# GpSimd subtractions in pieces of 256 columns, one-hot tables with the pairs innermost, logits with x stationary

### What does this kernel compute?

```python
def _L0_ffn_ref(x, Wg, bg, W1, b1, W2, b2):
    gate_logits = jnp.einsum('bsd,de->bse', x, Wg) + bg
    gate_probs = jax.nn.softmax(gate_logits, axis=-1)
    topk_probs, topk_idx = jax.lax.top_k(gate_probs, TOP_K)      # TOP_K = 2
    topk_probs = topk_probs / jnp.sum(topk_probs, axis=-1, keepdims=True)
    onehot = jax.nn.one_hot(topk_idx, NUM_EXPERTS, dtype=x.dtype)
    weights = jnp.einsum('bske,bsk->bse', onehot, topk_probs)
    h = jnp.einsum('bsd,edf->bsef', x, W1) + b1
    h = jax.nn.gelu(h, approximate=False)
    y = jnp.einsum('bsef,efd->bsed', h, W2) + b2
    return jnp.einsum('bsed,bse->bsd', y, weights)

x = x + jnp.tanh(g_xattn[0]) * _L0_xattn_ref(_layernorm(x), ctx_1024, ...)
x = x + jnp.tanh(g_ffn[0]) * _L0_ffn_ref(_layernorm(x), ...)
x = x + jnp.tanh(g_xattn[1]) * _L1_xattn_ref(_layernorm(x), ctx_1024, ...)
x = x + jnp.tanh(g_ffn[1]) * _L1_ffn_ref(_layernorm(x), ...)
```

### Which lines change?

- `w2_lo` and `x_lo` on GpSimd: each subtraction over 1024 columns becomes four over 256; those who wait for it count four times as far.
- The addition of epsilon to the variances goes from GpSimd to VectorE.
- The logits: the transposed x is the stationary operand and the gate weights (8 columns) the moving one, so that they come out by token; the copy of the logits by expert and the products that turned them back are gone.
- The one-hot tables are laid out [element, 8 pairs of (choice, tile)] and not [pair, element]; `iota_lo`, `iota_hi` and `token` are held spread out to match, and TensorE reads the tables with a stride of 8 elements.
- The conversion of `lohi` is two operations, which also sort it by group.
- The four operations that make the weights `topw` go from the end of the stage into the experts' stage, ahead of its loop on VectorE.

```diff
@@ -738 +738 @@
...
         NG = T // GT
+        W2_PARTS = 4
         g_o = 5 * WW
...
         xT_g = view(region_b, g_o + 4 * GT * D, [2, 2, C, 2 * P])
-        logits_T = wkv1_early[0:E, 0].rearrange("p a b n -> p a (b n)")
         w_o = WW
@@ -764 +764 @@
...
         c_o = i_o + NCOL + 6 * T
-        iota_lo = view(work, c_o, [P], F16)
-        iota_hi = view(work, c_o + 64, [NH], F16)
-        token = view(work, c_o + 64 + NH // 2, [T], F16)
-        h_o = c_o + 64 + NH // 2 + T // 2
-        oh_lo = view(work, h_o, [2, 2, GT, P], F16)
-        oh_hi = view(work, h_o + 2 * GT * P, [2, 2, GT, NH], F16)
+        PER_G = 2 * GT
+        iota_lo = wkv1_early[:, 0, 0].rearrange("p s n -> p (s n)").bitcast(F16).rearrange("p (n q) -> p n q", q=PER_G)
+        iota_hi = wkv1_early[:, 0, 1].rearrange("p s n -> p (s n)").bitcast(F16)[:, 0:NH * PER_G].rearrange("p (n q) -> p n q", q=PER_G)
+        token = view(work, c_o, [NG, 2, GT], F16)
+        h_o = c_o + T
+        oh_lo = view(work, h_o, [2, P, PER_G], F16)
+        oh_hi = view(work, h_o + 2 * GT * P, [2, NH, PER_G], F16)
         p_o = h_o + 2 * GT * (P + NH)
...
         lohi_i = view(work, p_o + 2 * T, [2, 2 * T], I32)
-        lohi = view(work, p_o + 6 * T, [2, 2, T], F16)
+        lohi = view(work, p_o + 6 * T, [2, NG, 2, GT], F16)
         t_o = p_o + 8 * T
@@ -869 +870 @@
...
                 act.wait_ge(s_w2[1], 16 * 3)
-            wait(act, s_wlo, q - 1)
+            wait(act, s_wlo, W2_PARTS * (q - 1))
             nc.scalar.activation(piece_b16[:, q, 0, :], w2_raw(q), ACT.Copy, scale=WS).then_inc(s_whi, 1)
...
             pool.wait_ge(s_whi, 2 * q + 2)
-            nc.gpsimd.tensor_tensor(piece_b16[:, q, 1, :], w2_raw(q), piece_b16[:, q, 0, :],
-                                    ALU.subtract).then_inc(s_wlo, 1)
+            for k in range(W2_PARTS):
+                cols = slice(k * Q2 // W2_PARTS, (k + 1) * Q2 // W2_PARTS)
+                nc.gpsimd.tensor_tensor(piece_b16[:, q, 1, cols], w2_raw(q)[:, cols], piece_b16[:, q, 0, cols],
+                                        ALU.subtract).then_inc(s_wlo, 1)
         pGX = banks[:, 0:2, :].rearrange("p a (c n) -> p a c n", c=C)
@@ -904 +907 @@
...
                     for g in range(NG):
-                        sp.wait_ge(s_xl, g + 1)
+                        sp.wait_ge(s_xl, GT * (g + 1))
                         sp.wait_ge(s_xh, g + 1)
@@ -923 +926 @@
...
                                             pattern=[[1, P]], channel_multiplier=-1).then_inc(s_gc, 1)
-                    nc.gpsimd.iota(iota_lo, pattern=[[1, P]], base=0, channel_multiplier=0,
+                    nc.gpsimd.iota(iota_lo, pattern=[[1, P], [0, PER_G]], base=0, channel_multiplier=0,
...
-                    nc.gpsimd.iota(iota_hi, pattern=[[1, NH]], base=0, channel_multiplier=0,
+                    nc.gpsimd.iota(iota_hi, pattern=[[1, NH], [0, PER_G]], base=0, channel_multiplier=0,
...
-                    nc.gpsimd.iota(token, pattern=[[P, T]], base=-T * P // 2, channel_multiplier=1,
+                    nc.gpsimd.iota(token, pattern=[[GT * P, NG], [0, 2], [P, GT]], base=-T * P // 2, channel_multiplier=1,
...
                     nc.gpsimd.memset(ones_t, 1.0).then_inc(s_gc, 1)
-                    def reciprocal_roots(k, g0, g1):
-                        cols = slice(GT * g0, GT * g1)
-                        n = GT * (g1 - g0)
-                        pool.wait_ge(s_ag, GT * g1)
-                        nc.gpsimd.tensor_tensor(rs_all[:, 1, cols], mv_all[:, cols, 1], eps.to_broadcast([P, n]), ALU.add).then_inc(s_rs, 1)
-                        pool.wait_ge(s_rs, 2 * k + 1)
-                        nc.gpsimd.tensor_tensor(rs_all[:, 0, cols], rs_all[:, 1, cols], minus_half.to_broadcast([P, n]), ALU.pow).then_inc(s_rs, 1)
+                    def reciprocal_roots(g):
+                        cols = slice(GT * g, GT * (g + 1))
+                        pool.wait_ge(s_ve, g + 1)
+                        nc.gpsimd.tensor_tensor(rs_all[:, 0, cols], rs_all[:, 1, cols], minus_half.to_broadcast([P, GT]),
+                                                ALU.pow).then_inc(s_rs, 1)
                     def x_lo(g):
...
                         wait(pool, s_st[g % 2], 16 * (g // 2))
-                        nc.gpsimd.tensor_tensor(xs_g[:, g % 2, :, 1, :], xn_g[:, g % 2], xs_g[:, g % 2, :, 0, :],
-                                                ALU.subtract).then_inc(s_xl, 1)
-                    reciprocal_roots(0, 0, 1)
+                        for j in range(GT):
+                            nc.gpsimd.tensor_tensor(xs_g[:, g % 2, j, 1, :], xn_g[:, g % 2, j], xs_g[:, g % 2, j, 0, :],
+                                                    ALU.subtract).then_inc(s_xl, 1)
+                    reciprocal_roots(0)
                     for g in range(NG):
                         if g + 1 < NG:
-                            reciprocal_roots(g + 1, g + 1, g + 2)
+                            reciprocal_roots(g + 1)
                         x_lo(g)
@@ -958 +960 @@
...
                     nc.scalar.copy(b1_cols[:].rearrange("p e f -> p (e f)"), pB1).then_inc(s_b1, 1)
-                    def logits_copy(g, par):
-                        act.wait_ge(s_lt, g + 1)
-                        nc.scalar.copy(logits_T[:, par], banks[0:E, 3 + par, :]).then_inc(s_lc, 1)
                     def step(g, par, h):
@@ -970 +967 @@
...
                             act.wait_ge(s_tx, 2 * g + (pair + 1))
-                            wait(act, s_lt, g - 1)
+                            wait(act, s_lg, g - 1)
                             nc.scalar.copy(xT_g[:, par, pair], pGX[:, pair]).then_inc(s_tc, 1)
-                        if not isinstance(g, int) or g > 0:
-                            logits_copy(g - 1, 1 - par)
                     pairs(act, NG, step)
-                    logits_copy(NG - 1, 1)
                     for q in range(N2):
@@ -998 +992 @@
...
                             product(g - 1, 1 - par)
-                        if not isinstance(g, int):
-                            back(g - 2, par)
                     def product(g, par):
...
                             pe.wait_ge(s_tc, 2 * g + (pair + 1))
-                            for c in range(C):
-                                last = nc.tensor.matmul(banks[0:E, 3 + par, pair * 2 * P:(pair + 1) * 2 * P], wg[:, c, :],
-                                                        xT_g[:, par, pair, c, :], start=(c == 0), stop=(c == C - 1))
-                        last.then_inc(s_lt, 1)
-                    def back(g, par):
-                        pe.wait_ge(s_lc, g + 1)
-                        for j in range(GT):
-                            last = nc.tensor.matmul(banks[:, 2, bass.ds(g * (GT * E) + j * E, E)],
-                                                    logits_T[:, par, j * P:(j + 1) * P], ident[0:E, 0:E],
-                                                    start=True, stop=True)
+                            for j in range(2):
+                                at = bass.ds(g * (GT * E) + (2 * pair + j) * E, E)
+                                for c in range(C):
+                                    last = nc.tensor.matmul(banks[:, 2, at], xT_g[:, par, pair, c, j * P:(j + 1) * P],
+                                                            wg[:, c, :], start=(c == 0), stop=(c == C - 1))
                         last.then_inc(s_lg, 1)
...
                     product(NG - 1, 1)
-                    back(NG - 2, 0)
-                    back(NG - 1, 1)
                     pe.wait_ge(s_se, 2)
@@ -1035 +1016 @@
...
                             for j in range(GT):
-                                last = nc.tensor.matmul(pSlot, oh_lo[:, par, k, j, :], oh_hi[:, par, k, j, :],
+                                last = nc.tensor.matmul(pSlot, oh_lo[:, par, :, k * GT + j], oh_hi[:, par, :, k * GT + j],
                                                         start=first and k == 0 and j == 0,
@@ -1055 +1036 @@
...
                             nc.vector.bn_aggr(mv_all[:, t, :], stats[:, t, :]).then_inc(s_ag, 1)
+                        cols = slice(GT * g, GT * (g + 1))
+                        dve.wait_ge(s_ag, GT * (g + 1))
+                        nc.vector.tensor_scalar(rs_all[:, 1, cols], mv_all[:, cols, 1], EPS, None, ALU.add).then_inc(s_ve, 1)
                     def group_xn(g):
-                        wait(dve, s_xl, g - 1)
+                        wait(dve, s_xl, GT * (g - 1))
                         wait(dve, s_tx, 2 * (g - 1))
                         wait(dve, s_xh, g - 1)
-                        dve.wait_ge(s_rs, 2 * g + 2)
+                        dve.wait_ge(s_rs, g + 1)
                         for j in range(GT):
@@ -1123 +1107 @@
...
                     link(nc.vector.tensor_scalar(lohi_i[:, 1, :], flat, P.bit_length() - 1, None, ALU.arith_shift_right))
-                    link(nc.vector.tensor_copy(lohi.rearrange("p a k t -> p a (k t)"), lohi_i))
+                    for part in range(2):
```

(31 more changed lines are left out.)

### Where does the old version spend its time?

The page is one execution under the profiler, slowest core; times in us unless marked ns, Lnnn a source line. Parts: engine busy times, 40 slices in busy tenths (PEclk is TensorE's granted clock), DMA queues, the critical chain, the costliest instruction groups (busy, mean ns, idle before and its releaser), DMA issues. The chain is left out here.

```text
span 1295.6 us, 29480 instructions
## 1 busy us (share of the span) xinstructions
PE 1131.1 (87%) x8900; PEld 904.9 (70%) x8901; DVE 947.4 (73%) x1803; ACT 667.7 (52%) x1798; POOL 630.1 (49%) x688
## 2 busy tenths in 40 slices
PE   6699999964149999999999999987999999976777
PEld 4478888842039989888888898774677777753333
DVE  4799999887955555555555554265999999978997
ACT  2499999747413333233333322343666666646665
POOL 4677777567511111111111111045899999664540
PEclk9799999987559999999999999997999999989999
DMA  5250000065013111111111122221111111000001
GB/s 168 90 172 2 1 1 2 1 223 168 0 49 98 49 49 49 49 49 49 49 49 46 44 48 56 87 60 34 34 33 33 33 33 34 9 1 1 33 33 66
DMA packets 51179, 67.34 MB, mean 52 GB/s; under 512 B 6708, under 2 KB 41648, under 8 KB 50993
## 3 DMA queue, kind: packets, MB, share of 16 engines
q1 hardware_dynamic: 44209, 47.69, 11.5%
q0 software_dynamic: 6912, 18.88, 5.4%
HBM read 47.95 MB, written 18.61 MB: 51 GB/s over the span
## 5 line engine op out<-in xcount | busy, mean ns | idle before, releaser
L1299 ACT ACTIVATE work<-banks,b_cols 128x256 f32<-128x256 f32 x312 | 131.0, 471 | 300.5 <-PE banks L1237 300.5
L572 ACT ACTIVATE work<-banks,nmax 128x77 f32<-128x77 f32 x1024 | 228.9, 388 | 0.2
L1237 PE MATMUL banks<-work,region_a 128*128 128x256 f16 x1872 | 226.1, 275 | 0.9 <-DVE work L1310 0.9
L1252 PE MATMUL banks<-region_b,work 128*128 x1872 | 223.3, 273 | 0.0
L691 PE MATMUL banks<-region_b,work 128*128 128x256 f16 x1920 | 221.2, 273 | 1.9 <-DVE x_res L511 1.9
L691 PEld LDWEIGHTS banks<-region_b,work 128*128 128x128 f16 x1920 | 188.4, 98 | 24.3 <-DVE work L499 1.5
L1237 PEld LDWEIGHTS banks<-work,region_a 128*128 x1872 | 184.1, 99 | 24.2 <-issue 1.2
L1252 PEld LDWEIGHTS banks<-region_b,work 128*128 128x128 f16 x1872 | 181.5, 98 | 20.3
L1317 DVE CAST work<-work 128x512 f16<-128x512 f32 x156 | 66.3, 425 | 152.1 <-ACT work L1299 152.1
L1203 POOL COPY idx_ring<-slot_token 128x2 int32 (+1 forms) x41 | 7.5, 183 | 334.6 <-PE banks L1226 308.0
L625 POOL TENSOR_TENSOR work<-work,srec 128x1232 f32<-128x1232 f32 x64 | 143.8, 2246 | 35.4 <-DVE srec L545 35.4
(11 more groups left out here) (221 smaller groups left out, 1773.4 us busy)
## 6 DMA issues: line engine op xcount, KB each, us to landing
ys<-work SPq DMA_DIRECT2D x39, 256.0 KB, 2.1
region_a<-in_L_ffn_W SPq DMA_DIRECT2D x31, 256.0 KB, 2.8
region_b<-in_L_ffn_W SPq DMA_DIRECT2D x7, 1024.0 KB, 7.3
x_res<-in_x SPq DMA_DIRECT2D x4, 1024.0 KB, 11.0
xs<-region_b SPq DMA_DIRECT2D x8, 512.0 KB, 3.7
out<-x_res SPq DMA_DIRECT2D x8, 512.0 KB, 2.9
wkv_early<-in_L_xattn_w_kv SPq DMA_DIRECT2D x6, 256.0 KB, 3.3
work<-xs,idx_ring POOLq DMA_INDIRECT x80, 2.8
```

The source lines that it names most:

```text
L572: nc.scalar.activation(S[:, par, h * SK:(h + 1) * SK], pS[:, b, at:at + SK], ACT.Exp, bias=nmax[:, par, h:h + 1], scale=softmax_scale).the ...
L1237: last = nc.tensor.matmul(banks[:, b, (f % 2) * TT:(f % 2) * TT + TT], wA[:, bass.ds(e, 1), o:o + P].rearrange("p a m -> p (a m)"), xgT[:, ...
L1252: last = nc.tensor.matmul(pY[:, s, :], hh[:, b, ph, k, s * P:(s + 1) * P], wB[:, bass.ds(e, 1), o:o + D].rearrange("p a m -> p (a m)"), st ...
L1299: nc.scalar.activation(hf[:, b % 2, k * TT:(k + 1) * TT], banks[:, b, k * TT:(k + 1) * TT], ACT.Gelu, bias=b1f[:, bass.ds(e * FC + (2 * b ...
```

### How long did it take before?

| | |
|---|---|
| median of 3 runs | 1297.07 us (1296.31 to 1301.48) |
| the profiled execution | 1297.37 us, its span 1295.6 us |
| PE, DVE, ACT, POOL busy | 1131.1, 947.4, 667.7, 630.1 us |

### What was expected?

VectorE and GpSimd set the routing stage's time in turn; VectorE alone would save 6 + 17 + 9 + 1 us, but GpSimd, done at about 346 us instead of the stage's 368, leaves 22 us: 1274 us, between 1265 and 1284.

### Faster or slower?

The edit saved 0.65% of the run time.

The changed kernel took 1289.05 us (median, 1285.06 to 1292.28), the kernel before 1296.08 us in the same rounds: ratio 0.9935, interval 0.9918 to 0.9952. It is 7 us faster, 15 us short of what was forecast. The profiled executions have spans of 1290.1 and 1295.6 us.

What follows compares the result with a forecast made beforehand.

Steps and rivals of the forecast that it cites:

- The sum's 22 us: Routing stage: GpSimd done at about 346 us, tables sharing the time, where the stage ended at 368; gain passed on whole.
- The chain, 17 us less: VectorE's serial chain in the routing stage: fifteen operations waiting for GpSimd take 12 us, not 29, at about 0.8 us each.
- The tables, 9 us less: One-hot tables on VectorE behind the chain: pairs innermost nearly double the rate, 2.64 to some 1.5 us a group, 21 to 12.
- GpSimd, 44 us for 64 W2 subtractions in pieces of 256 columns: GpSimd in the routing stage: 64 pieces at 0.62 us are 40 us, 44 with hand-overs to VectorE, done at about 346 us.
- The first part, 6 us earlier: Before the chain: logits lose two copies and the turning back; both engines start some 6 us earlier, at about 301 us.
- a normalize step no longer held for 2 us: Before the chain: a step of each group of four tiles no longer held for 2 us, part of the 6 us.
- The four operations moved out, 1 us: VectorE in the routing stage: moving four operations out saves 1 us.

### Why was the prediction wrong?

It forecast 22 us less, 7 were measured. The new layout of the one-hot tables alone brought as much as the whole change (1289.62 us against 1298.36). The largest term of the sum, a shorter chain of VectorE operations that choose experts and slots, was real and worth nothing on top of it. It moved the tables beside the W2 subtractions, and there they held each other up: 22.8 us of tables and 50.6 us of subtractions, where 12 and 44 were reckoned. That is the first step that failed. The second is the part ahead of the chain, which was to end 6 us earlier and ended 6.6 us later. GpSimd was to be done some 82 us after the stage's start; it was at 96.4, and VectorE at 97.3. (The sum's 22 us from 1297 give 1275; the forecast said 1274.)

**The chain, 17 us less: right as a term.** It was said that VectorE's operations wait for whole GpSimd operations and that shorter ones shorten each wait. The chain went from 38.0 us to 22.3, by 15.7; the same operation from 2.23 us to 0.78. The Trainium skill says on its page "SBUF — State Buffer", in "SBUF: two separate sides", that GpSimd and a VectorE operation with two inputs in SBUF lock one pair of ports, and the loser waits for the end of the whole instruction. The trace agrees: the long operations of the kernel before end within 0.3 us after a GpSimd operation of 2.2 us.

**The tables, 9 us less: wrong beside the pieces.** It was said that the new layout near doubles the rate. That holds for the operation: with GpSimd idle 0.69 us for 1024 elements, where the old layout took 1.22; 12.3 us of tables against 21.1. "VectorE: DVE Perf Modes" of the Trainium skill, in "What auto-detection actually checks", gives two elements a cycle where every tensor is 16-bit with step 1 or -1; these rows agree, for the old layout with its repeated innermost element and for the new one. But the shorter chain moved the tables from behind GpSimd's work to beside it. There each operation took about 0.47 us more, and the tables 22.8 us, 1.7 more than before. The prediction said that "the tables share the time with it" and still took 12 us for them.

**GpSimd, 44 us for 64 W2 subtractions in pieces of 256 columns: too low.** They took 50.6 us in the whole change. With half of them held until the tables were done, those 32 took 20.1 us, 0.63 us each, so 40 us were right and 4 for handing over were not: it was 10.6. Of that, some 7.5 us arose beside the tables, where 23 pieces took 22.0 us and not 14.5. With the pieces alone, where the tables run at the old rate, the 64 took 60.4 us and ended the stage, and the kernel took 1294.9 us, 0.26% less than before (ratio 0.9974, interval 0.9945 to 1.0003). Without the pieces but with all the rest it took 1290.96 us (ratio 0.9936), no worse than the whole (0.9935): in that profile the chain is 13.6 us longer, the tables are 10.5 us shorter.

**The first part, 6 us earlier: wrong in sign; the step is that the logits get cheaper.** The chain started 49.9 us after the stage's start, 6.6 later than before, and GpSimd's W2 work at 45.8 us, 1.8 later than before, where 38 were reckoned. These 7.6 us against the forecast and the 6.6 in GpSimd's own time make up the 14 by which it ended late. I counted the copies and the turning back that go, and not the weight loads that come: with x stationary TensorE loads 128 float32 columns for each 8 it multiplies, and its granted clock, which had risen to 1.00 (2.4 GHz) in the kernel before from about 277 us on, stayed at 0.50 (1.2 GHz) though it was busy in 25.00 of 25 us. A group took 5.0 us and not 4.4. The page "TensorE: Matmul & The Clock Gate" of the Trainium skill, in "What's actually happening", lets the clock follow how busy the array has been; by these rows a record of TensorE's busy time is not a measure of that, as the kernel before had 1.00 at 22.69 us busy of 25. What keeps the clock at 0.50 is open: with two wide products more in each group it was at 1.00 for some ten us and fell back.

The new logits alone made the kernel 0.2% slower (interval 0.02 to 0.41%) and put the chain's start 4.7 us back; GpSimd's W2 work started at 43.9 us there, before at 44.0. So they explain most of the chain's delay and why GpSimd gained nothing, as ScalarE, which it waits for, then waits 13.6 us for TensorE's transposes; they do not explain that GpSimd started later. The two longer iotas (index rows that GpSimd writes, 1.93 and 1.28 us), ahead of the first normalize step, account for that: in the kernel with the layout alone the chain's start moved by 2.8 us and GpSimd's by 2.7. The other reason for the 6 us, a normalize step no longer held for 2 us, brought nothing either: with the pieces alone that step took 0.75 us and not 1.78, but in most groups three or four of the four were held and not one, and the chain started at 43.1 us, before at 43.3.

**The four operations moved out, 1 us: plausible.** They run at 362.40 to 363.49 us, while VectorE waits for rows (5.73 us of idle time behind them); no run takes them alone.

Open is how much the old logits would give the whole change. With them it took the same 1289.05 us, but its profiled execution has 5.2 us of waits for the write of x, and the whole change 2.3, which the kernel before does not have. No single part accounts for these waits: with the pieces alone they are 4.1 us, with the layout alone 2.8, with the new logits alone and with all but the pieces none. The attribution also goes by medians of 6 to 10 runs, so differences of 2 us between kernels are not shown; the run with half of the subtractions held is a single one.

### What carries over to other kernels?

Shortening the waits for a contended resource pays only if the engine that holds it has slack: add up what both engines need of it, in the stage as it will then be, before counting the gain. Two gains that each stand in the profile of before can be alternatives, since the first moves the second into other company. When a product is turned so that the narrow side moves, count its weight loads, and look at which clock they run: here the four products of two tiles, with their loads, took 1.88 us at 0.50 and 1.06 at 1.00.

### What did the runs show of the hardware?

- Working side by side costs both VectorE and GpSimd: beside the tables a GpSimd piece of 256 columns took 0.97 us instead of 0.68, and each VectorE operation nearly 0.5 us more. Holding GpSimd back for 15 us let the tables end 13 us earlier and the stage only 7 us later.
- TensorE's clock stayed at 0.50 through 25 us in which its records show it busy without a gap, with 8 moving columns behind each load of 128, between transposes; with wider products among them it was up for some ten us and fell back. The same loads and products took 1.88 us at 0.50 and 1.06 at 1.00.
- TensorE reading the tables with a stride of 8 elements took 1.40 us for eight products of 128x128 by 128x82 in float16 and not 0.73, at the same clock of 0.50. With the tables at their full rate VectorE waited 0.2 us for it in every second group.
